# Flamingo block in fp32: the opening of the kernel put in another order

### Which function is being tuned?

```python
# attention; b=8, s=256, 16 heads of 64; the softmax runs over the heads of one token
q = (layernorm(x) @ Wq.T + bq).reshape(b, s, 16, 64)
k = (ctx @ Wk.T + bk).reshape(b, s, 16, 64)
v = (ctx @ Wv.T + bv).reshape(b, s, 16, 64)
attn = softmax(einsum('bshd,bsgd->bshg', q, k) / 8, axis=-1)
o = einsum('bshg,bsgd->bshd', attn, v)
x = x + tanh(g_xattn) * (transpose(o, (0, 2, 1, 3)).reshape(b, -1, 1024) @ Wo.T + bo)
# experts; F = 512
h = layernorm(x)
gates, chosen = sparsemixer_top2(h @ router_w.T)          # [2048, 2] each
for e in range(8):
    y = (silu(h @ w_gate[e].T) * (h @ w_up[e].T)) @ w_down[e].T
    out = out + gate_of(e) * y
x = x + tanh(g_ffn) * out
```

### Which lines change?

GpSimd clears the blanks, now in three pieces, behind its low part of batch 0's context, no longer ahead of it. The first half of the query weights comes, and is split, in two quarters, so that q0 waits for one quarter only. The output weights are loaded last and are split within the body of batch 0, their low part on VectorE and no longer on GpSimd. The unit v3 of batch 0 is projected between its first two score steps, ahead of the turning of the next batch's tokens, which stood ahead of the second score step and now stands behind it in batch 0. One of VectorE's transposes in batch 0 is a step later.

```diff
@@ -50,6 +50,10 @@
 WGU, WD = KC * 2 * F, F // P * D
 GATE, UP = 0, KC * F
 HALF_E = E // 2
+HALVES = (slice(0, HD // 2), slice(HD // 2, HD))
+Q_PARTS = (slice(0, HD // 4), slice(HD // 4, HD // 2), HALVES[1])
+QK_PARTS, V_PARTS, O_PARTS = len(Q_PARTS) + 2, (5, 6), (7, 8)
+SPLIT_OF = {"q0": 1, "q1": 2, "q2": 3, "k0": 4, "k2": 5}
 LO_ORDER = (2, 3, 0, 1, 4, 5, 6, 7)
 OUTS = 4
 SOFT_T = (2 * 8 + 1) * BLOCK
@@ -314,14 +318,15 @@
 
         def weights(i):
 
-            half = i % 2
-            if i < 4:
-                cols = slice(half * HD // 2, (half + 1) * HD // 2)
-                return raw_qk[:, i // 2, :, cols], w_qkv[:, HI, i // 2, :, cols], w_qkv[:, LO, i // 2, :, cols]
-            if i < 6:
-                cols = slice(half * HD // 2, (half + 1) * HD // 2)
-                return raw_v[:, :, cols], w_qkv[:, HI, 2, :, cols], w_qkv[:, LO, 2, :, cols]
-            at = slice((i - 6) * NCH // 2, (i - 5) * NCH // 2)
+
+            if i < QK_PARTS:
+                which = int(i >= len(Q_PARTS))
+                cols = Q_PARTS[i] if i < len(Q_PARTS) else HALVES[i - len(Q_PARTS)]
+                return raw_qk[:, which, :, cols], w_qkv[:, HI, which, :, cols], w_qkv[:, LO, which, :, cols]
+            half = (i - QK_PARTS) % 2
+            if i < QK_PARTS + 2:
+                return raw_v[:, :, HALVES[half]], w_qkv[:, HI, 2, :, HALVES[half]], w_qkv[:, LO, 2, :, HALVES[half]]
+            at = slice(half * NCH // 2, (half + 1) * NCH // 2)
             return raw_o[:, at, :], w_o[:, HI, at, :], w_o[:, LO, at, :]
 
         def batch_of(dram, b):
@@ -371,8 +376,8 @@
                 used[bank_no] = used[bank_no] + 1
 
         add_uses(-1, [(i % 2, name) for i, name in enumerate(("tokens",) + OPENING)])
-        add_uses(0, [(i % 2, name) for i, name in enumerate(USES) 
-                      if name not in ("out0", "out1", "turned", "logits", "rank")])
+        add_uses(0, [((i + 1) % 2, name) for i, name in enumerate(
+            name for name in USES if name not in ("out0", "out1", "turned", "logits", "rank"))])
         add_uses(1, [(i % 2, name) for i, name in enumerate(USES)])
         used = [n + (B - 3) * len(USES) // 2 for n in used]
         add_uses(B - 1, [(0, "out0"), (1, "out1"), (0, "last0"), (1, "last1")])
@@ -434,9 +439,8 @@
             sp.dma_start(xp[:, :, :], tiled(batch_of(x_perm, 0))).then_inc(xp_in, 16)
             sp.dma_start(cst[:, :], const).then_inc(cst_in, 16)
             sp.dma_start(b_qk[:, :, :], bqk).then_inc(bias_in, 16)
-            for half in range(2):
-                cols = slice(half * HD // 2, (half + 1) * HD // 2)
-                sp.dma_start(raw_qk[:, 0, :, cols], wq[:, :, cols]).then_inc(wq_in[half], 16)
+            for part, cols in enumerate(Q_PARTS):
+                sp.dma_start(raw_qk[:, 0, :, cols], wq[:, :, cols]).then_inc(wq_in[part], 16)
             sp.dma_start(cx[:, :, :], ctx_t[0]).then_inc(cx_in, 16)
             sp.dma_start(raw_qk[:, 1], wk).then_inc(raw_in[0], 16)
             sp.dma_start(raw_v[:, :, :], wv).then_inc(raw_in[1], 16)
@@ -445,10 +449,10 @@
             sp.dma_start(w_r[:, :, :], router).then_inc(small_in, 16)
             sp.wait_ge(xln_done, 1)
             sp.dma_start(xp[:, :, :], tiled(batch_of(x_perm, 1))).then_inc(xp_in, 16)
-            sp.dma_start(raw_o[:, :, :], wo).then_inc(raw_in[2], 16)
             sp.dma_start(b_v[:, :], bv).then_inc(bv_in, 16)
             sp.wait_ge(cx_done, 1)
             sp.dma_start(cx[:, :, :], ctx_t[1]).then_inc(cx_in, 16)
+            sp.dma_start(raw_o[:, :, :], wo).then_inc(raw_in[2], 16)
 
             def keys_to_other_half(b):
                 for i in range(4):
@@ -470,7 +474,7 @@
                 apart(sp, passed)
                 at_least(sp, o_done, STEPS * b)
                 if isinstance(b, int) and b == 0:
-                    sp.wait_ge(qk_split, 4)
+                    sp.wait_ge(qk_split, QK_PARTS)
                 apart(sp, passed)
                 sp.dma_start(v_g, vs.rearrange("m f -> (m f)").rearrange("(g p d) -> p g d", p=P, d=2 * DK))\
                     .then_inc(v_in, 16)
@@ -587,8 +591,8 @@
                         pe.wait_ge(cx_done, b + 1)
                     if opening and kind == "v":
                         pe.wait_ge(vo_split, i % 2 + 1)
-                    if opening and kind != "v" and i % 2 == 0:
-                        pe.wait_ge(qk_split, ("q", "k").index(kind) * 2 + i // 2 + 1)
+                    if opening and name in SPLIT_OF:
+                        pe.wait_ge(qk_split, SPLIT_OF[name])
                     made = free_for(b - 1, name)
                     if kind == "v":
                         t, half = i // 2, i % 2
@@ -739,11 +743,14 @@
                     project(b + 1, units)
 
                 scores(b, 0)
-                if not first:
+                if first:
+                    project(0, ("v3",))
+                    scores(b, 1)
+                    turn_tokens(b + 1)
+                else:
                     project_out(b - 1, 0)
-                turn_tokens(b + 1)
-                scores(b, 1)
-                if not first:
+                    turn_tokens(b + 1)
+                    scores(b, 1)
                     project_out(b - 1, 1)
                 scores(b, 2)
                 ahead("v0")
@@ -787,7 +794,7 @@
 
             pe.wait_ge(cst_in, 16)
             turn_tokens(0)
-            project(0, OPENING)
+            project(0, OPENING[:-1])
             batches(pe, body)
             route_c(B - 2)
             route_a(B - 1)
@@ -931,9 +938,9 @@
                         .then_inc(gu_hi, 1)
 
             def split(i):
-                act.wait_ge(wq_in[i] if i < 2 else raw_in[i // 2 - 1], 16)
+                act.wait_ge(wq_in[i] if i < len(Q_PARTS) else raw_in[(i - len(Q_PARTS)) // 2], 16)
                 raw, high, _ = weights(i)
-                nc.scalar.activation(high, raw, ACT.Copy).then_inc(split_hi if i < 4 else vo_hi, 1)
+                nc.scalar.activation(high, raw, ACT.Copy).then_inc(split_hi if i < QK_PARTS else vo_hi, 1)
 
             def body(b, left):
                 if left == 0:
@@ -954,6 +961,9 @@
                 copy_out(b + 1, "k0")
                 exps(b, 3)
                 copy_out(b + 1, "k2")
+                if first:
+                    split(O_PARTS[0])
+                    split(O_PARTS[1])
                 if not first:
                     route_a(b - 1)
                 copy_out(b + 1, "q0")
@@ -970,20 +980,19 @@
             tokens_out(0)
             split(1)
             context_hi(0)
+            split(2)
             act.wait_ge(bias_in, 16)
             act.wait_ge(bias_done, 1)
             copy_out(0, "q0")
-            split(2)
             split(3)
+            split(4)
             copy_out(0, "q2")
-            split(4)
-            split(5)
+            split(V_PARTS[0])
+            split(V_PARTS[1])
             copy_out(0, "k0")
             act.wait_ge(small_in, 48)
             nc.scalar.activation(g_tanh[:, :], g_in[:, :], ACT.Tanh).then_inc(tanh_done, 1)
             copy_out(0, "k2")
-            split(6)
-            split(7)
             copy_out(0, "k3")
             batches(act, body)
             route_a(B - 2)
@@ -1147,6 +1156,11 @@
                 raw, high, low = weights(i)
                 nc.vector.tensor_tensor(low, raw, high.bitcast(F32), ALU.subtract).then_inc(qk_split, 1)
 
+            def split_o(i):
+                dve.wait_ge(vo_hi, i - V_PARTS[0] + 1)
+                raw, high, low = weights(i)
+                nc.vector.tensor_tensor(low, raw, high.bitcast(F32), ALU.subtract).then_inc(vo_split, 1)
+
             def expert_lo(e, half):
                 dve.wait_ge(gu_hi, 2 * LO_ORDER.index(e) + half + 1)
                 nc.vector.tensor_tensor(gu_half(e, LO, half), gu_half(e, LO, half).bitcast(F32),
@@ -1252,7 +1266,9 @@
                 if not isinstance(b, int) or b >= 2:
                     gates_of(b - 2)
                     places(b - 2)
-                if not first:
+                if first:
+                    copy_out(0, "v3")
+                else:
                     residual(b - 1, 0)
                 masked(b, 1)
                 tokens_lo(b + 1)
@@ -1261,8 +1277,10 @@
                     expert_lo(3, 0)
                 if not first:
                     residual(b - 1, 1)
-                turned(b, 0)
+                    turned(b, 0)
                 masked(b, 2)
+                if first:
+                    turned(b, 0)
                 ahead("v0")
                 inverse(b, 1)
                 masked(b, 3)
@@ -1282,10 +1300,14 @@
                 result(b, 1)
                 turned(b, 3)
                 ahead("q1")
-                if not first:
+                if first:
+                    split_o(O_PARTS[0])
+                else:
                     largest(b - 1)
                     choices(b - 1)
                 result(b, 2)
+                if first:
+                    split_o(O_PARTS[1])
```

(16 more changed lines are left out.)

### Where does the old version spend its time?

One profiled execution on the slowest core, in us unless ns is written; L12 is line 12 of the kernel. 1 busy time (PEld: TensorE's weight loads), 2 busy tenths in 40 slices (PEclk: granted clock), 3 DMA queues, 4 the chain that ended last, 5 costly groups with the idle time before them and its releaser, 6 DMA issues.

```text
span 547.2 us, 18935 instructions
## 1 busy us (share of the span) xinstructions
PE 485.4 (89%) x6772; PEld 425.1 (78%) x6773; DVE 392.7 (72%) x1341; ACT 268.8 (49%) x816; POOL 174.6 (32%) x145
## 2 busy tenths in 40 slices
PE   1977999899999999999997623999999999999991
PEld 1956889789888898898886622788888888888881
DVE  5764768868787787787868675897667667666661
ACT  3655265464463654737536452444544554454440
POOL 3443022252261431614507050223322332332232
PEclk9998999989999999999998955999999999999997
DMA  8559267263551633625429972133223323332321
GB/s 292 191 174 280 73 191 237 90 192 73 170 170 58 216 77 136 184 64 176 100 80 365 415 264 86 30 58 60 50 47 58 55 50 49 58 49 47 58 37 21
DMA packets 38496, 69.47 MB, mean 127 GB/s; under 512 B 4656, under 2 KB 22832, under 8 KB 36912
## 3 DMA queue, kind: packets, MB, share of 16 engines
q1 hardware_dynamic: 31168, 58.95, 34.4%
q0 software_dynamic: 7152, 9.34, 10.0%
q10 hardware_dynamic: 128, 0.53, 0.4%
HBM read 38.62 MB, written 22.86 MB: 112 GB/s over the span
## 4 chain that ended last, share of the span: by engine, by line
PE 78%; DVE 9%; issue 5%; ACT 3%; DMA 2%; POOL 1%; SPq 1%; POOLq 0%; DVEq 0%; ACTq 0%
PE pj L815 20%; PE pj L605 16%; PE po L844 10%; PE pj L596 8%; PE pj L715 5%; PE ps L632 5%; PE po L651 5%; PE ps L836 4%; PE ps L807 2%; DVE soft L1099 2%; PE pj L691 1%; ACT soft L894 1%; PE pj L615 1%; DMA expert_rows<-blank_rows 1%; DVE toks L1069 1%
## 5 line engine op out<-in xcount | busy, mean ns | idle before, releaser
L815 PE MATMUL pj<-gu,xg_t 128*128 x468 | 127.5, 410 | 1.1 <-DVE xg_t L1436 1.1
L1570 POOL DMA_INDIRECT out<-y,w_out x39 | 61.0, 1564 | 152.5 <-DVE y L1423 136.1
L894 ACT ACTIVATE soft<-soft,s_min 128x64 f32<-128x64 f32 x256 | 85.4, 336 | 44.3 <-DVE s_min L1099 44.3
L815 PEld LDWEIGHTS pj<-gu,xg_t 128*128 128x128 f32 x468 | 83.5, 192 | 15.2 <-issue 1.5
L1023 ACT ACTIVATE hid_t<-ps 128x512 fp32r<-128x512 f32 x39 | 23.4, 599 | 94.5 <-PE ps L836 94.5
L1431 DVE TENSOR_TENSOR w_down<-w_d,w_down 128x1024 fp32r<-128x1024 f32 x39 | 47.8, 1226 | 27.6 <-ACT w_down L1009 27.6
L844 PEld LDWEIGHTS po<-w_down,hid_t 128*128 128x128 f32 x468 | 61.2, 191 | 4.6 <-DVE hid_t L1441 1.6
L1500 POOL TENSOR_TENSOR soft<-soft,s_inv 128x512 f32<-128x512 f32 x32 | 34.7, 1084 | 90.3 <-DVE s_inv L1106 90.1
L844 PE MATMUL po<-w_down,hid_t 128*128 128x256 f32 x468 | 62.2, 283 | 1.4 <-DVE hid_t L1441 1.4
L1099 DVE CUSTOM_DVE_ANT_0 soft<-ps,cst 128x64 f32<-128x64 f32 x256 | 39.7, 220 | 19.0 <-PE ps L632 18.7
L605 PE MATMUL pj<-xln_t,w_qkv 128*128 128x256 f32 x384 | 51.5, 292 | 1.8 <-DVE xln_t L1157 1.5
(11 more groups left out here) (147 smaller groups left out, 753.8 us busy)
## 6 DMA issues: line engine op xcount, KB each, us to landing
k_n<-k_n SPq DMA_DIRECT2D x64, 128.0 KB, 2.3
values_by_token<-by_turns SPq DMA_DIRECT2D x16, 512.0 KB, 2.6
gu<-in_wgu SPq DMA_DIRECT2D x8, 1024.0 KB, 10.9
xg<-expert_rows SPq DMA_DIRECT2D x39, 129.0 KB, 2.0
w_d<-in_wd SPq DMA_DIRECT2D x8, 512.0 KB, 9.8
toks<-in_x_perm SPq DMA_DIRECT2D x8, 256.0 KB
cx<-in_ctx_t SPq DMA_DIRECT2D x8, 256.0 KB, 4.6
toks<-in_x SPq DMA_DIRECT2D x8, 256.0 KB
```

Source lines behind the costliest of these rows:

```text
L815: mm = nc.tensor.matmul(out[:, :], xg_t[:, slot, xpart, c * P:(c + 1) * P], gu[:, bass.ds(col + (wpart * WGU + at + c * F), F)], start=(k ...
L894: ins = nc.scalar.activation(soft[:, n, k, :], soft[:, n, k, :], ACT.Exp, bias=s_min[:, n, k:k + 1], scale=-1.0, accum_out=s_sum[:, n, k:k ...
L1570: pool.indirect_dma_start(out_rows, bass.IndirectOffsetOnAxis(ap=w_out[:, out, 1:2].bitcast(I32), axis=0), y[:, out % 2, :], None, compute ...
```

### What were the times without the change?

| | |
|---|---|
| time, median of 3 runs | 549.12 us (549.03 to 550.98) |
| profiled execution, its own time | 549.04 us |
| its span | 547.2 us |
| TensorE busy | 485.4 us, 89% of the span |
| VectorE / ScalarE / GpSimd busy | 392.7 / 268.8 / 174.6 us |
| TensorE's share of the chain that ended last | 78% |
| TensorE busy in the first 3 of 40 slices (13.7 us each), tenths | 1, 9, 7 |
| keys moved by DMA, 128 KB each, issue to landing | 2.3 us median |
| `wq` half / `wk` / `wv` / `wo`, issue to landing | 6.0 / 8.2 / 9.9 / 8.9 us |

### What was predicted before the run?

Where the change acts, a chain of hand-overs binds, TensorE waiting for tokens and query weights. Terms 3.0 + 0.85 + 1.5 - 0.4 = about 4.9 us, with 0.2 us charged in batch 0: 544.4 us, range 542.8 to 546.6.

### Faster or slower?

New time over old: 0.9871, so faster.

The changed kernel takes 542.14 us (median, 539.91 to 543.01), the kernel before 549.08 us (544.95 to 550.98, a run beside the changed kernel included): a ratio of 0.9871 with a 95% interval of 0.9833 to 0.9909. Over all runs on record of the two, beside the experiments too, it is 6.5 us (medians 548.69 of 30 and 542.18 of 8).

What follows compares the result with a forecast made beforehand.

Steps and rivals of the forecast that it cites:

- 4.9 us in the opening: Ahead of batch 0's first scores: 3.0 for the earlier start, 0.85 for the splits, 1.5 for v3, less 0.4 sticking out.
- The start of the projections: Opening: normalization ends near 6.6 us, not 9.49, weights come about 1 us earlier; first projection at about 9.2, not 12.23.
- That the others follow by the same 3 us: Opening, behind the first projection: the other engines follow TensorE's earlier start and move along, keeping the 3.0 us.
- the forecast's 3.0 us: Opening: gain at the first projection, with the memset behind the context's low part and half the bytes in the first weights.
- The output weights' splits and v3: Opening: splits moved from ahead of the last key copy return about 0.85 us of TensorE idle; v3 leaving the path, 1.5.
- 0.4 that would stick out in batch 0: Batch 0: v3, 1.5 us, goes where TensorE waited 1.06 us for VectorE's minima; up to 0.4 us exceeds that wait.
- the keys' transfer: Before the first scores: issued last at 29.27, 2.3 us to land; moved by 3 plus 2 us, there by some 28.
- Batch 0 as a small loss: Batch 0: the output weights' splits return there, where ScalarE idles and VectorE lacks its routing steps; 0.2 us charged.
- a way to lose time: Batch 0: memset and splits on VectorE delay query copies and results, TensorE stalls and runs at lower clock: 550.5 us; slower 0.03.

### Why was the prediction wrong: batch 0 gave 2.7 us that were not counted?

**The measured cause.** The change made the kernel about 7 us faster (542.14 against 549.08 us, ratio 0.9871, 0.9833 to 0.9909). In the traces 4.07 us of it are there when TensorE starts the first score step (33.32 to 29.25 us): the tokens' normalization freed of GpSimd's clearing, the first weights in quarters, the output weights' splits out of ScalarE's way, one value unit taken out of the path. Another 2.68 us come between that step and the first one of batch 1, which followed it by 34.78 us before and 32.10 after (32.07 in a second trace): 1.2 us by which TensorE gets on sooner in the first weighing step, and 1.5 us at half clock that are not there. The rest of the kernel inherits both. The prediction had put 4.9 us in the opening and minus 0.2 us in batch 0: too much for the first, and the second with the wrong sign.

**The start of the projections: right.** The clearing had lengthened one normalization to 3.39 us; without it both together take 0.73 us. The first projection was forecast at 9.2 us, from 12.23, and came at 9.27. The weights in quarters alone give nothing of that: with only the clearing put back ahead, the first projection began at 12.17 us. They are needed beside it: before, ScalarE split the first half from 7.94 to 9.00 us and VectorE's low part of it takes 1.22, so that q0 could not have begun before about 10.2, an estimate from these rows.

**That the others follow by the same 3 us: wrong.** Of the 2.96 us only 2.10 were left when the first value unit began. ScalarE waited 2.73 us for batch 0's context with the second half of the query weights behind it, and VectorE's small copy was held until the moved memset ended; TensorE stood 0.69 and 0.62 us in q2 and q3. In a run with the same opening, only that transpose of batch 0 put back that is told of below, the context was taken up at 10.17 and not 11.65 us: TensorE had no hole, the first value unit kept 2.87 us, and the first score step came at 27.84 us, 5.5 earlier than before. Putting the clearing back ahead cost 2.90 us at the first projection but 0.90 at the first score step. So moving the clearing, the core of the forecast's 3.0 us, was worth 0.9 there; 3.17 of the 4.07 us came without it.

**The output weights' splits and v3: right in the sum, in part by luck.** The prediction counted 0.85 us for the splits and 1.5 for v3, less 0.4 that would stick out in batch 0: 1.95 us. From the first value unit to the first score step TensorE took 6.90 us before and 4.93 after, 1.97 less. The 0.85 us of idle time ahead of v1 are gone, as counted, and v3 took about 1.7 us with it. It fills the wait between the first two score steps, which start 2.77 us apart in both kernels, so none of the 0.4 us sticks out. In their place came a wait of 0.57 us of the first score step for the keys' transfer, which the prediction had called unlikely to matter: it had the last of these transfers issued 5 us earlier, and it was issued 2.46 earlier (29.27 to 26.81 us). With v3 back in the opening the first score step came 0.75 us later.

**Batch 0 as a small loss: wrong, and the main miss.** The change also moves one of VectorE's transposes a step later in batch 0, and the prediction gave that no term. Before, that transpose waited 1.16 us for GpSimd at the head of VectorE's queue, ahead of the third group of minima, for which TensorE waited 1.27 us in front of its fourth score step. The fourth score step gained 1.2 us of its own by that (5.28 earlier, the second one 4.07). A new wait for the values took this back at the first weighing step (4.07 earlier), and it was there again when TensorE got its next instructions (5.30 earlier; idle 1.84 us before, 0.62 after). So this is one amount of 1.2 us. The other is 3.4 us at half clock, which cost k2 and k3 1.53 us before (4.61 against 3.08 us) and are not there after. Of the clock the prediction had thought only as a way to lose time, while the kernel before already had such a stretch in this batch.

The runs bear this out in part. With the transpose alone put back in the changed kernel, the fourth score step came 1.9 us later behind the first, but batch 0 as a whole took 1.15 us more, with 1.06 us of low clock in it and the idle pieces of the weighing step gone. With the transpose alone moved in the kernel before, batch 0 took 2.48 us less, 0.96 of it at the weighing step; the rest came because the stretch of low clock lay on a unit with a wait behind it, as it also did in a run with the transpose unmoved. The median fell by 1.4 us with an interval that touches zero (ratio 0.9978, 0.9950 to 1.0005). So about 1 us of the transpose is seen in traces and not clear of the noise of the times. The splits moved into batch 0, for which 0.2 us were charged, show no more: the one new wait of TensorE behind them is 0.20 us, for VectorE, ahead of v3 of batch 1.

**What stays open.** Why batch 0 has a stretch of half clock in the kernel before and in all five kernels between the two, and none in either trace of the changed kernel, is not settled. Idle time alone does not sort them: with the clearing put back ahead, TensorE had holes of 0.81 and 0.70 us at the weighing step and the clock fell, with 1.14 and 0.62 us it did not. Nor does the program alone: with only the blank rows written later, the clock fell 10 us sooner than in the kernel before, while TensorE had done the same work at the same times within 0.15 us. The 1.5 us of the 7 that the trace puts down to it are therefore seen, and not explained. Elsewhere such stretches come and go: between 286 and 304 us the kernel before has one, the changed kernel two in its first trace and none in its second. What the query weights in quarters are worth behind the first projection, no run shows.

### What carries over to other kernels?

Read every line of a reordering as a term, those on an engine off the path too: an instruction that waits at the head of an in-order queue holds up what stands behind it, and that can be what TensorE waits for. When work at the start is pulled forward, look which transfer lands last in the new order and what is queued behind it; here the context's transfer and what stood behind it took back 0.9 us of 3. Large transfers that nobody waits for are not free while an engine runs through long unrolled code, since its next instructions come through the same DMA engines.

### What did the runs show of the hardware that was not expected?

TensorE can stand without instructions in straight code: 1.84 us while two transfers of 1.9 MB together were under way and the DMA share was 1.04 to 1.13; none with those transfers issued later, and then 1.66 and 1.58 us in the two places where the engines were full instead (share 1.04 to 1.11 where the first began, 1.01 to 1.11 at the second). In each of eight such pieces one packet of the instruction queue moved 2.1 to 3.0 us before TensorE went on.

A stretch of half clock between 36 and 56 us lasts 3.4 us in each of the six traces that have one, but its price depends on what it falls on: 1.53 us on 24 back-to-back matmuls, 1.06 on another such unit ahead of a step that then had no idle piece, nothing on a unit with a wait behind it. And its place is not fixed by the program: two kernels that did the same up to 40 us had it from about 40.6 and from about 51 us.

The first 24 matmuls of the projections take 5.30 us in the kernel before (4.83 in the changed one) and the next 24 about 3.0 (twice 1.67 for twelve in the changed one), with the granted clock shown as full throughout: 0.22 us for each matmul, and then 0.13. What slows the first ones does not stand in that column.
